# Transposing the second normalisation's result by DMA instead of TensorE, in a gated linear recurrence layer with a low-rank mixture behind it

**Profile.** One profiled execution on the slowest core, in us unless ns is written; L12 is line 12 of the kernel. 1 busy time (PEld: TensorE's weight loads), 2 busy tenths in 40 slices (PEclk: granted clock), 3 DMA queues, 4 the chain that ended last, 5 costly groups with the idle time before them and its releaser, 6 DMA issues.

```text
span 1476.3 us, 20470 instructions; the slowest of 8 cores (1466.3 to 1476.3 us)
## 1 busy us (share of the span) xinstructions
PE 1383.0 (94%) x6930; PEld 639.7 (43%) x6930; DVE 728.0 (49%) x1230; ACT 437.6 (30%) x732; POOL 479.1 (32%) x264
## 2 busy tenths in 40 slices
PE   1899999997999999999999999999989989988996
PEld 1444444443444444444444444444434434434443
DVE  5566432751364265156236426515545555565554
ACT  3555433213232322322323232232213222222211
POOL 1005254553352535253525253525042012121200
PEclk9999999998999999999999999999999989999998
DMA  9921147999632314132313231412496123413012
GB/s 257 238 77 50 23 75 100 121 132 129 90 58 58 58 29 86 30 57 47 69 29 61 54 57 30 86 30 57 162 315 236 58 104 125 172 57 114 30 58 86
DMA packets 34196, 136.77 MB, mean 93 GB/s; under 512 B 4272, under 2 KB 12592, under 8 KB 26928
## 3 DMA queue, kind: packets, MB, share of 16 engines
q0 software_dynamic: 14272, 54.70, 24.4%
q1 hardware_dynamic: 19824, 80.77, 15.8%
HBM read 164.97 MB, written 37.75 MB: 137 GB/s over the span
## 4 chain that ended last, share of the span: by engine, by line
PE 79%; DVE 8%; DMA 5%; issue 4%; ACT 1%; POOL 1%; SPq 1%; DVEq 0%; ACTq 0%; POOLq 0%
PE ps L460 49%; PE ps L516 13%; PE ps L447 7%; PE ps L563 3%; PE ps L546 3%; DMA gt<-mid 2%; DMA tsum<-x 2%; DVE mid L763 2%; DVE bst L726 1%; DMA ring<-x 1%; PE ps L430 1%; DVE tmp L847 1%; PE ps L529 1%; DVE mid L859 1%; DVE g L941 1%
## 5 line engine op out<-in xcount | busy, mean ns | idle before, releaser
L460 PE MATMUL ps<-xn,ring 128*128 128x512 bf16 x2240 | 508.1, 380 | 13.7 <-ACT tmp L651 13.0
L460 PE MATMUL ps<-tsum,ring 128*128 128x512 bf16 x1680 | 387.1, 380 | 4.7 <-POOL ring L375 2.5
L847 DVE TENSOR_TENSOR tmp<-tmp,ps 128x512 f32<-128x512 f32 x210 | 143.6, 686 | 438.1 <-PE ps L460 437.0
L460 PEld LDWEIGHTS ps<-xn,ring 128*128 128x128 bf16 x2240 | 218.5, 98 | 282.3 <-issue 22.5
L460 PEld LDWEIGHTS ps<-tsum,ring 128*128 128x128 bf16 x1680 | 164.3, 98 | 205.9 <-issue 10.3
L651 ACT ACTIVATE tmp<-ps 128x512 f32<-128x512 f32 x210 | 124.4, 595 | 371.1 <-PE ps L460 370.1
L367 POOL DMA_DIRECT2D ring<-wp x70 | 38.7, 556 | 486.6 <-PE ps L460 446.4
L447 PE MATMUL ps<-xn,ring 128*128 128x512 bf16 x640 | 142.4, 382 | 2.8 <-ACT xn L595 2.7
L419 POOL TENSOR_TENSOR ring<-ring 128x2048 f32<-128x2048 f32 x10 | 45.1, 4513 | 169.8 <-ACT ring L680 169.8
L859 DVE TENSOR_TENSOR mid<-mid,tmp 128x512 bf16<-128x512 bf16 x84 | 92.2, 1098 | 14.5 <-DVE tmp L847 14.5
L447 PEld LDWEIGHTS ps<-xn,ring 128*128 128x128 bf16 x640 | 62.2, 98 | 77.4 <-issue 6.7
(11 more groups left out here) (107 smaller groups left out, 1091.9 us busy)
## 6 DMA issues: line engine op xcount, KB each, us to landing
ring<-wp POOLq DMA_DIRECT2D x80, 512.0 KB, 8.4
tsum<-x SPq DMA_DIRECT2D x16, 1024.0 KB, 10.6
ring<-x SPq DMA_DIRECT2D x10, 1024.0 KB, 6.3
out<-ring SPq DMA_DIRECT2D x10, 1024.0 KB, 4.3
gt<-mid SPq DMA_DIRECT2D x64, 128.0 KB, 2.7
wob<-wo POOLq DMA_DIRECT2D x16, 512.0 KB, 23.3
tmp<-x SPq DMA_DIRECT2D x6, 1024.0 KB, 14.0
xn<-wob SPq DMA_DIRECT2D x12, 512.0 KB, 15.5
```

The costliest lines, as they stand in the source:

```text
L460: mm = e.matmul(ps[bank][:, :], wpart(s, fixed[p])[:, k * 128:(k + 1) * 128], moving[p][h][:, k * 512:(k + 1) * 512], start=(first and k = ...
L847: e.tensor_tensor(dst, dst, ps[bank][:, :], ALU.add).then_inc(d_add, 1)
```

**Starting point.**

| | before |
|---|---|
| median of 3 runs | 1477.94 us (1477.67 to 1478.81) |
| profiled execution's own time | 1477.97 us |
| span of its slowest core | 1476.3 us (cores 1466.3 to 1476.3) |
| TensorE busy | 1383.0 us, 94% |
| VectorE busy | 728.0 us, 49% |
| ScalarE busy | 437.6 us, 30% |
| GpSimd busy | 479.1 us, 32% |
| SyncE's DMA queue | 80.77 MB, 15.8% of 16 engines' span |

**Computes.**

```python
# per sequence: x is [T=2048, D=2048]
xn  = rmsnorm(layernorm(x))                               # first normalisation
f   = sigmoid(xn @ Wf.T + bf);  z = (xn @ Wz.T) * sigmoid(xn @ Wzg.T)
h   = linear_scan(f, z)                                   # h_t = f_t h_{t-1} + z_t
gated = silu(xn @ Wga.T) * (xn @ Wgb.T) * h
x   = x + gated @ Wout.T + bout + layernorm(x)
# second part: routed low-rank feed-forward
h2  = layernorm(x)                                        # second normalisation
sc  = h2 @ Wr.T                                           # 32 experts
g   = softmax(sc) masked to its top 2, renormalised
hU  = h2 @ U                                              # 32 experts x rank 16
out = (g * hU) @ V * (0.9 + 0.2 * (g @ sigmoid(attr @ Wa)))
x   = x + out
```

**Patch.** The transposes of T leave TensorE, and the two copies from PSUM leave ScalarE and VectorE. Instead SyncE issues one transposing transfer per chunk, from h2 to h2T in SBUF, as soon as both halves of h2 are written and H of the chunk before has read h2T. SyncE now walks through `STEPS` too: the transfer of T, the store of the result in V (followed, as before, by the load of a later chunk of x, which waits for that store), and the last load of gated values, which it now issues at W of chunk 8 and no longer after six stores. H waits for the transfer's semaphore; N of the next chunk waits for it before it overwrites h2.

```diff
@@ SyncE
-            for c in range(NC):
-                if c == 6:
+            for kind, c, n in STEPS:
+                i = c % XSLOT
+                if kind == "T":
+                    e.wait_ge(a_h2, c + 1)
+                    e.wait_ge(d_h2, c + 1)
+                    if c:
+                        e.wait_ge(p_hu, c)
+                    e.dma_start_transpose(out=h2T.rearrange("p (k t) -> p k t", t=128), in_=h2).then_inc(l_h2T, 16)
+                elif kind == "V":
+                    e.wait_ge(d_ring, ring_at[("V", c, ND - 1)])
+                    e.dma_start(out=out_h[c * 128:(c + 1) * 128, :], in_=X[i]).then_inc(s_out[i], 16)
+                    if c + XSLOT < NC:
+                        load_X(c + XSLOT)
+                elif kind == "W" and (c, n) == (8, 0):
                     e.wait_ge(p_w, 32)
                     load_gt(3)
-                i = c % XSLOT
-                e.wait_ge(d_ring, ring_at[("V", c, ND - 1)])
-                e.dma_start(out=out_h[c * 128:(c + 1) * 128, :], in_=X[i]).then_inc(s_out[i], 16)
-                if c + XSLOT < NC:
-                    load_X(c + XSLOT)
@@ TensorE
-                elif kind == "T":
-                    e.wait_ge(a_h2, c + 1)
-                    e.wait_ge(d_h2, c + 1)
-                    if c:
-                        e.wait_ge(a_t2, c)
-                        e.wait_ge(d_t2, c)
-                    else:
-                        e.wait_ge(a_aw, 1)
-                    for k in range(KD):
-                        mm = e.transpose(psb[6 + k // 8][:, (k % 8) * 128:(k % 8 + 1) * 128], h2[:, k * 128:(k + 1) * 128], idbf[:])
-                        if k % 8 == 7:
-                            mm.then_inc(p_t2, 1)
                 elif kind == "H":
-                    e.wait_ge(a_t2, c + 1)
-                    e.wait_ge(d_t2, c + 1)
+                    e.wait_ge(l_h2T, 16 * (c + 1))
@@ ScalarE, in N
                     if c:
-                        e.wait_ge(p_t2, 2 * c)
+                        e.wait_ge(l_h2T, 16 * c)
@@ ScalarE
-                elif kind == "T":
-                    e.wait_ge(p_t2, 2 * c + 1)
-                    if c:
-                        e.wait_ge(p_hu, c)
-                    e.activation(h2T[:, 0:D // 2], psb[6][:, :], AF.Identity).then_inc(a_t2, 1)
@@ VectorE
-                elif kind == "T":
-                    e.wait_ge(p_t2, 2 * c + 2)
-                    if c:
-                        e.wait_ge(p_hu, c)
-                    e.tensor_copy(h2T[:, D // 2:D], psb[7][:, :]).then_inc(d_t2, 1)
```

More of the change, by code:

```diff
@@ L197, in build_program @@
     l_wo = [sem(f"l_wo{n}") for n in range(ND)]
-    l_u, l_v = sem("l_u"), sem("l_v")
+    l_u, l_v, l_h2T = sem("l_u"), sem("l_v"), sem("l_h2T")
     s_gt = [sem(f"s_gt{i}") for i in range(4)]
@@ L202, in build_program @@
     s_out = [sem(f"s_out{i}") for i in range(XSLOT)]
[L203 to L206, removed]
+    p_aw, p_t1, p_proj, p_prod, p_w, p_sc, p_hu, p_g, p_v = map(
+        sem, ("p_aw", "p_t1", "p_proj", "p_prod", "p_w", "p_sc", "p_hu", "p_g", "p_v"))
+    a_aw, a_ln, a_xn, a_ev1, a_grp, a_copy, a_fn, a_res, a_r2, a_h2, a_sc, a_exp, a_gt, a_step = map(
+        sem, ("a_aw", "a_ln", "a_xn", "a_ev1", "a_grp", "a_copy", "a_fn", "a_res", "a_r2", "a_h2", "a_sc", "a_exp",
               "a_gt", "a_step"))
-    d_wab, d_var, d_q, d_xn, d_ev1, d_grp, d_tsum, d_add, d_fn, d_scan, d_gated, d_ring, d_var2, d_nb2, d_h2, d_t2, d_negm, \
+    d_wab, d_var, d_q, d_xn, d_ev1, d_grp, d_tsum, d_add, d_fn, d_scan, d_gated, d_ring, d_var2, d_nb2, d_h2, d_negm, \
         d_gu, d_step = map(
             sem, ("d_wab", "d_var", "d_q", "d_xn", "d_ev1", "d_grp", "d_tsum", "d_add", "d_fn", "d_scan", "d_gated", "d_ring",
-                  "d_var2", "d_nb2", "d_h2", "d_t2", "d_negm", "d_gu", "d_step"))
+                  "d_var2", "d_nb2", "d_h2", "d_negm", "d_gu", "d_step"))
     g_tsum, g_wsum, g_res = sem("g_tsum"), sem("g_wsum"), sem("g_res")
```

**Forecast.** The prediction took TensorE to set the pace in the last stage (output product and feed-forward). Its terms, -16 + 18 + 20 + 4 = +26 us, gave 1504 us, range 1461 to 1580.

**Outcome.** About level: a run takes 0.45% more time than it did.

The changed kernel takes 1486.03 us (median of five runs) against 1478.81 us for the kernel before (also five); the ratio is 1.0045 (95% interval 1.0029 to 1.0061), so it is slower by about 6.6 us. In some executions the cores of one die show a lower clock and take longer: medians here are over all runs, while ratios, ranges and differences in us leave those executions out. The forecast was +26 us; its range holds the measured time, but to a time as good as unchanged it gave a chance of 0.05.

What follows compares the result with a forecast made beforehand.

Steps and rivals of the forecast that it cites:

- direction: Whole kernel: slower, with chance 0.57, against 0.38 for faster and 0.05 for same.
- TensorE saves 1.06 us per chunk, 16 us in all: Last stage: sixteen 128x128 transposes per chunk leave TensorE, 1.06 us in a steady chunk, 16 us over 15 chunks.
- The transfer takes about 7 us, so each of 15 chunks waits 1.2 us, 18 us: Between h2 and router matmul: 512 KB transfer estimated at 7 us against 5.8 us available, 18 us over 15 chunks.
- A load of x ahead of the transfer costs 2 us in ten chunks, 20 us: SyncE's queue: the 1 MB load of x just ahead of the transfer adds 2 us in each of ten chunks, 20 us.
- The last chunk hides nothing of the 7 us and pays 3.9 us more: Last chunk: router matmul started 3.1 us after the transposes' start; with a 7 us transfer instead, 3.9 us more.

**Why the forecast's size and reason were wrong, and its direction was luck.**

The main cause of the outcome: SyncE's order. The loads of gated values (2 MB each) and of x were issued ahead of the transposing transfers. Moving only those loads behind the transfers, with every transfer kept, took the kernel from 0.45% slower than the kernel before to 1.66% faster (1455.3 us). That is 31 us lost to the order in the change as made: 14 us by the load ahead of the first transfer and about 17 us by the later ones. (Gains and losses here go by each run's ratio to the kernel before that was measured beside it.)

- "TensorE saves 1.06 us per chunk, 16 us in all": right in kind, a little large. The transposes overlap with their neighbours, and the period of a steady chunk fell from 22.25 to 21.36 us, 0.89 us a chunk, 13.4 us in 15.
- "The transfer takes about 7 us, so each of 15 chunks waits 1.2 us, 18 us": this is the step that failed. The transfer lands in 4.3 us, inside the 5.8 us for which TensorE has other work in a steady chunk before it needs h2T, and in the steady chunks TensorE waits 0. The estimate doubled a plain transfer's 3.4 us without a row for the doubling; on it hung 18 of the 26 us. The reason given for it, that rows are broken into small pieces, does hold: each transfer adds 2080 packets under 512 B. But they did not cost that time.
- "A load of x ahead of the transfer costs 2 us in ten chunks, 20 us": right in kind, and near in its sum by luck. A load issued 3.3 us ahead costs nothing. In five chunks (3 to 7) the transfer waited behind a store's landing, or landed in 7.0 to 11.2 us right behind a load, and TensorE waited 0.8 to 5.6 us. Moving the loads of x and the last 2 MB load of gated values, and nothing else, brought 1469.8 us, about 17 us less than the changed kernel.
- "The last chunk hides nothing of the 7 us and pays 3.9 us more": it paid 1.3 us more, because the transfer took 4.3 us and not 7.
- Left out: the first chunk. A 2 MB load of gated values stands in SyncE's program ahead of the loop that now holds the transfers, and waits for the very output group that ends just before the router matmul. TensorE idled 10.65 us there, and its next matmuls took 5.78 us instead of 3.61. Moving that load alone brought 1472.2 us, 14 us less. The program showed the load's place; the forecast looked only at what follows a store.
- Left out as well, on the other side: 11 us of gain that have nothing to do with transposes. In the kernel before, VectorE's scaling of g ran into GpSimd's residual sum in two chunks and took 4.5 us instead of 0.3; the changed timing no longer meets it. Holding the sum back in the kernel before, with TensorE's transposes kept, took it from 1479.3-1480.0 to 1468.65 us.

The account, in us: -13.4 (transposes) - 11 (g beside the sum) + 1.3 (last chunk) + 31 (order of the loads) = +8; measured +6.6. It is an estimate, as its terms come from different runs. The traces bear it out for the last stage, from the first output matmul to the end of the span (means of the eight cores): 403.5 us before, 406.8 us in the changed kernel, and 379.1 us with the loads moved, 24.4 us less than before, where -13.4 - 13.7 (g, in these traces) + 1.3 gives -25.8.

So the direction came out right by luck: it hangs on two terms that the forecast did not have. Without the wait of the first chunk (14 us) the change would have come out faster, as the run with that load moved did, by 0.53%.

The Trainium skill, page "DMA: Bandwidth & Descriptors", section "Issuing engines are not separate DMA queues", says that transfers from whichever engine share the same 16 DMA engines and interleave there. The runs agree: with the transfers issued from ScalarE's queue, the one beside 3 MB of loads still took 10.7 us to land, and the kernel 1464.8 us, not 1455.3. The page "SBUF — State Buffer", section "Who interferes with whom", of the Trainium skill says that VectorE and GpSimd share a port pair, that a VectorE tensor_scalar, which g is, can need it, and that whichever instruction starts first holds it until its end. The trace of the kernel before agrees: g ended 0.05 us after the 4.49 us sum that had started 0.04 us ahead of it.

**What to carry to other kernels.**

A transfer that replaces compute has to be placed in its queue's program, not only in the data flow: list everything that the issuing engine waits for and issues ahead of it, and put bulk loads that nobody needs soon behind it. A time that no row shows should enter the sum as an open range with the free time beside it, not as a guess that carries the sign. And before a gain or a loss is put down to a change, look for waits in the kernel before that hang on a few hundredths of a microsecond, since any retiming can remove or bring them.

**What the runs showed of the hardware that was not expected.**

- A transposing transfer of 512 KB from SBUF to SBUF lands 4.3 us after its issue, hardly longer than a plain 1 MB store (3.9 us); its issue holds SyncE for 2.0 us, and up to 9.1 us when loads stand right ahead of it.
- A load issued behind a transfer can delay it when it comes from another queue. With the transfers on ScalarE's queue and the loads on SyncE's, the 1 MB loads of chunks 5 and 6 were issued 0.8 to 2.5 us after the transfer, before its own issue had ended, and the transfer landed in 7.1 to 11.0 us on the eight cores. With all of them on SyncE's queue the load followed 0.1 us after the end of the transfer's issue, and the transfer landed in 4.2 to 4.5 us in the same chunks.
- A VectorE operation of 0.3 us (g, 128x32) took 4.5 us where GpSimd's sum had started 0.03 to 0.06 us ahead of it, in two chunks on all eight cores of the kernel before. Where the sum started 0.13 us or more behind g, g took 0.3 us.
